# Two 64-column tiles for every matmul of the expert and last stages of a four-stage transformer kernel

## The chip, the cores and the metric

The kernel runs on one core of one Trainium2 chip. The metric is the device time of one execution in microseconds (us). Device times are given as the median of the runs.

## What is computed

Two layers on 128 samples of 93 tokens (16 image patches and 77 text tokens) with 64 features. All in fp32 at the interface. In short:

```python
h = tok(x, W, b)                       # patches of 16 x 16 x 3, 128 images -> (128, 16, 64)
h = concat([h, txt], axis=1)           # 93 tokens of 64 features, 128 samples
h = h + window_attention(layernorm(h)) # windows of 64 tokens, 8 heads of 8, 93 padded to 128
h = h + top2_of_8_experts(layernorm(h))# gate x @ Wg, experts 64 -> 256 (gelu) -> 64
h = h + rwkv_attention(layernorm(h))
h = h + shared_and_top2_of_4(layernorm(h)) # shared 64-64-128-64, experts 64-128-64-64 (relu)
```

`window_attention` cuts each sample, padded from 93 to 128 tokens, into windows of 64. The gates pick the two best of 8 (or 4) experts and weigh them by a softmax of two. Each stage adds its result to `h`.

## The kernel before

The residual `h` stays in SBUF as [93 tokens, 128 samples, 64]. Four stages follow one another: attention (with the patch embedding), experts, time mixing, and the last stage (shared and expert MLPs). Each works through 32 groups of GB = 4 samples. T = 93 tokens, so a group has N = 372 columns. Every engine has its own program, a software pipeline of steps: in step i it works on several groups at once at different points (group i+2, i+1, i, i-1), in an order written out by hand in its `steps`. Engines meet through counting semaphores. Nothing is planned at run time; what delays one instruction delays all behind it on its engine.

**Numbers.** TensorE products that need precision use fp32, and each is carried out in two passes over the moving columns, two records in the profile. Where the moving data was split beforehand the kernel uses f16: the layer-normed input is a high and a low f16 half stacked on 128 partitions (`norm_parts`), and the weights have a `_hi` and a `_lo` tensor, so that a product is two f16 matmuls with 128 rows.

**Names and lines.**
- `Norm.turn` (L310): per group four f16 transposes of [93, 128] norm parts to [128, 93] columns; `columns` on ScalarE (L705, L1265, L1705) copies them to `xt`.
- `Gate.multiply` (L981): gate logits; per sample and weight half one matmul with stationary `xt` (93 columns) and E = 8 or 4 moving columns: 8 per group. VectorE reads them from L995 on. `Gate.turn` (L1109) transposes the gate weights, `Gate.place` (L1114) copies them.
- Attention: `scores` (L572, L576), `gather` (L658, L663), `project`, `queries_keys` (L619), then on ScalarE `place_keys` (L715) and `copy_gathered` (L771). `project` starts with the bias products L587 and L589 (stationary `onesh`, 96 columns, moving 256 columns), then for each of four samples a fp32 product with a stationary of 64 columns to partitions 0 to 63 (L594) and one of 32 columns to partitions 64 to 95 (L596).
- Experts: CH = 16 chunks of 128 hidden features. `first` (L1158) makes a chunk with two f16 matmuls, stationary 128 columns, moving 372. `spread` (L1169) spreads a gate weight over 128 partitions. `second` (L1179) multiplies a weighed chunk with a stationary of 64 columns, twice: samples 0 and 1 to partitions 0 to 63, samples 2 and 3 to partitions 64 to 127, 186 moving columns each. `biases` (L1188) is like it in f16. `turn_outputs` (L1200) does two fp32 transposes of 93 columns. ScalarE applies gelu (L1242), VectorE weighs (L1291). In a step TensorE goes four times through: four `first`, one `spread`, four `second`, one `spread`, with one of output turn, norm turn, gate product, gate turn between.
- Last stage: `first` (L1571, f16, 128 columns), `second` (L1588, 64 columns twice; L1591, 128 columns), `spread` (L1600), `third` (L1612 to L1621, 64 columns twice), `turn_outputs` (L1632), and the same `Norm.turn`, `Gate.turn` and `Gate.multiply`.

The time mixing stage is not touched.

Of the kernel before, what the change touches and what calls it, by code (L numbers as in the profile page):

```python
# [15 lines left out]
D = 64  # L16
# [3 lines left out]
GB = 4  # L20
# [11 lines left out]
TP = 96  # L32
# [83 lines left out]

class Core:
# [36 lines left out]
    def half(self, i):  # L154

        return self.bank[i][:, :].bitcast(F16)

# [5 lines left out]
class Norm:  # L163
# [141 lines left out]
    def turn(self, pe, g, p, out):  # L305

        k = self.k
        pe.wait_ge(self.lo, g + 1)
        for b in range(GB):
            last = self.nc.tensor.transpose(out[:, b * TE:b * TE + T], k.xs[:, p, b, :], k.ch("identh")[0:T, 0:T])  # L310
        last.then_inc(self.tr, 1)
# [177 lines left out]
def embed_and_attend(k, *inputs):  # L489
# [8 lines left out]
    with ExitStack() as ctx:  # L498
# [53 lines left out]
        def _(pe):  # L552
# [11 lines left out]
            def scores(g, p):  # L564
# [3 lines left out]
                for q in range(2):  # L568
                    pe.wait_ge(s_km, 2 * g + q + 1)

                    wait(pe, s_sub, 3 * (g - 1) + q + 1)
                    nc.tensor.matmul(bank[S0 + q][:, :], qd[:, p, q, 0:2 * WIN],  # L572
                                     km[:, p, q, :, 0:WIN], start=True, stop=True).then_inc(s_s, 1)
# [7 lines left out]
            def project(g, p):  # L581
                if not exists(g):
# [16 lines left out]
                last.then_inc(s_y, 1)  # L599

            def columns(g, p):
# [4 lines left out]
                n.turn(pe, g, p, k.half(XV))  # L606
# [39 lines left out]
            def gather(g, p):  # L646
# [4 lines left out]
                wait(pe, s_oe, g)  # L651
                if isinstance(g, int) and SECOND < g <= SECOND + 4:

                    pe.wait_ge(em.s_tok, g - SECOND + 1)
                for q in range(2):
                    pe.wait_ge(s_pe, 3 * g + q + 1)
                    for j in range(4):
                        nc.tensor.matmul(bank[O][32 * j:32 * j + 32, q * 128:(q + 1) * 128], v0[:, p, q, j, :, :].rearrange("p s f -> p (s f)"),  # L658
                                         p0[:, p, q, j * 128:(j + 1) * 128], start=True, stop=True)
                pe.wait_ge(s_pe, 3 * g + 3)  # L660
                for q in range(2):
                    for j in range(2):
                        last = nc.tensor.matmul(bank[O][64 * j:64 * j + 64, 256 + q * 64:256 + (q + 1) * 64],  # L663
# [33 lines left out]
        def _(act):  # L697
            def columns(g, p):
                if not exists(g):
# [6 lines left out]
                                     k.turned(XV), ACT.Copy).then_inc(s_xt, 1)  # L706
# [237 lines left out]
class Gate:  # L944
# [176 lines left out]
def mix_experts(k):  # L1121
# [7 lines left out]
    with ExitStack() as ctx:  # L1129
# [19 lines left out]
        def _(pe):  # L1149
            def first(g, r, c):  # L1150
# [6 lines left out]
                for m, w in enumerate((k.hi["w1"], k.lo["w1"])):  # L1157
                    last = nc.tensor.matmul(bank[HB + c % 4][:, 0:N], w[:, c * 128:(c + 1) * 128], xt[:, r, :],  # L1158
                                            start=m == 0, stop=m == 1)
                last.then_inc(s_h, 1)  # L1160

            def spread(g, p, e):
# [6 lines left out]
                nc.tensor.matmul(bank[WB + e % 2][:, 0:N], sel[:, e, :], gate.wt[:, p, :], start=True, stop=True).then_inc(s_wb, 1)  # L1169
# [724 lines left out]
```

## Time and profile before

| | us |
|---|---|
| median of 3 runs | 1213.39 |
| lowest | 1213.17 |
| highest | 5447.44 |
| the profiled execution | 1213.65 |
| its span, first to last instruction | 1211.8 |
| TensorE busy | 1069.9 (88%) |
| VectorE busy | 997.0 (82%) |
| ScalarE busy | 757.9 (63%) |
| GpSimd busy | 535.0 (44%) |
| mean granted TensorE clock | 0.971 of full |

The highest run is a single one far off the other two. In the profile, PE is TensorE (PEld its weight loads), DVE VectorE, ACT ScalarE, POOL GpSimd. The shape `128*64 128x186` reads: stationary of 128 rows and 64 columns, moving operand of 128 rows and 186 columns. A matmul's length in the records is its latency; consecutive ones overlap, so the distance between starts tells what one costs. The stages lie at about 30 to 380 us (attention), 380 to 830 us (experts), 830 to 980 us (time mixing) and 980 to 1212 us (last stage).

### The profile page before, as it was taken

What the parts mean: (1) busy time and instruction counts of PE and PEld (TensorE: products, weight loads), DVE (VectorE), ACT (ScalarE), POOL (GpSimd) and SP (SyncE); (2) the same over time, 40 slices, a digit from 0 to 9 for tenths busy, and PEclk for the clock granted to TensorE, in tenths of its full rate; (3) what the DMA queues carried; (4) which work ended last, traced back from release to release, by engine and by line L of the source; (5) the groups of instructions that cost most, each with busy time, mean ns of one, the idle gap of its engine ahead of it and who ended that gap; (6) DMA issues with size and microseconds to landing.
All of it is one profiled execution on the core that took longest, in us unless ns stands there. A gap on an engine that the chain in (4) does not pass through costs nothing. (4 is left out here: it accounts for less than half of the span.)

```text
span 1211.8 us, 34237 instructions
## 1 busy us (share of the span) xinstructions
PE 1069.9 (88%) x9474; PEld 672.7 (56%) x9474; DVE 997.0 (82%) x3522; ACT 757.9 (63%) x1971; POOL 535.0 (44%) x975
## 2 busy tenths in 40 slices
PE   2788888888877999999999999997777779999997
PEld 1355444444444666666666666666566635455553
DVE  1888999999996887878878788877999968888884
ACT  1476777777773666666666666664444447777774
POOL 1766777777762222222222222214555524444442
PEclk9699999999997999999999999998999979999999
DMA  5600000000000000000000000000000000000000
GB/s 187 227 6 6 1 0 0 0 0 0 1 2 1 2 2 2 0 1 1 1 1 1 1 1 1 2 2 1 1 0 0 1 1 16 15 13 16 13 15 18
DMA packets 6750, 16.87 MB, mean 14 GB/s; under 512 B 2630, under 2 KB 5606, under 8 KB 5862
## 3 DMA queue, kind: packets, MB, share of 16 engines
q1 hardware_dynamic: 6080, 15.69, 3.9%
q8 instruction: 33, 0.54, 0.2%
q14 instruction: 61, 0.50, 0.1%
q10 hardware_dynamic: 576, 0.13, 0.0%
HBM read 12.25 MB, written 3.05 MB: 13 GB/s over the span
## 5 line engine op out<-in xcount | busy, mean ns | idle before, releaser
L1291 DVE TENSOR_TENSOR e_weighed<-e_hidden,bank 128x372 f32<-128x372 f32 x512 | 272.9, 534 | 53.0 <-PE bank L1169 24.5
L1242 ACT ACTIVATE e_hidden<-bank,consts 128x372 f32<-128x372 f32 x512 | 256.8, 573 | 82.2 <-PE bank L1158 82.1
L1179 PE MATMUL bank<-e_weighed,consts 128*64 128x186 f32 x2048 | 191.2, 328 | 0.7
L302 POOL TENSOR_TENSOR norm_parts<-normed,norm_parts 93x256 f16<-93x256 f32 x128 | 87.3, 682 | 187.4 <-DVE norm_parts L284 184.6
L1158 PE MATMUL bank<-e_xt,w_hi 128*128 128x372 f16 x512 | 163.0, 323 | 0.0
L1158 PE MATMUL bank<-e_xt,w_lo 128*128 128x372 f16 x512 | 162.8, 322 | 0.0
L1179 PEld LDWEIGHTS bank<-e_weighed,consts 128*64 128x64 f32 x2048 | 134.9, 136 | 43.4 <-issue 16.9
L251 POOL TENSOR_TENSOR rstd<-var_eps,neghalf 93x4 f32<-93x4 f32 x128 | 129.3, 1010 | 10.0
L247 POOL TENSOR_TENSOR var_eps<-variances,eps 93x4 f32<-93x4 f32 x128 | 28.4, 222 | 227.4 <-DVE variances L235 226.9
L814 POOL TENSOR_TENSOR a_kmask<-a_k,consts 128x752 f32<-128x752 f32 x64 | 91.4, 1449 | 53.7 <-ACT a_k L715 53.7
L209 DVE BATCH_NORM_STATS2 stats<-residual 93x6 f32 (+1 forms) x512 | 84.1, 211 | 20.2 <-DMA residual<-tokens 19.8
L823 POOL TENSOR_TENSOR a_e<-a_e,a_rsum 128x512 f32<-128x512 f32 (+1 forms) x96 | 89.9, 951 | 11.2 <-DVE a_rsum L891 11.2
L572 PE MATMUL bank<-a_kmask,a_q 128*128 128x512 f32 x128 | 67.0, 647 | 25.0 <-ACT a_q L726 22.8
L1169 PE MATMUL bank<-e_wt,consts 128*128 128x372 f16 x256 | 83.6, 328 | 3.0 <-DVE e_weighed L1291 3.0
L1682 ACT ACTIVATE m_h<-bank,consts 128x372 f32<-128x372 f32 x96 | 54.9, 571 | 36.0 <-PE bank L1588 18.5
L272 DVE TENSOR_TENSOR normed<-centred,rstd 93x256 f32<-93x256 f32 x128 | 63.9, 499 | 13.1 <-POOL rstd L251 9.8
L1158 PEld LDWEIGHTS bank<-e_xt,w_lo 128*128 128x128 f16 x512 | 50.4, 98 | 29.1 <-issue 0.6
L1158 PEld LDWEIGHTS bank<-e_xt,w_hi 128*128 128x128 f16 x512 | 50.3, 98 | 23.6 <-issue 0.5
L294 ACT ACTIVATE norm_parts<-normed 93x256 f16<-93x256 f32 x96 | 39.7, 413 | 36.8 <-DVE normed L272 36.6
L1736 DVE TENSOR_SCALAR m_h<-bank,consts 128x372 f32<-128x372 f32 x64 | 38.7, 605 | 28.4 <-PE bank L1571 27.2
L223 DVE TENSOR_TENSOR means_squares<-stats 93x8 f32<-93x8 f32 x128 | 59.4, 464 | 1.8
L1502 DVE RECIPROCAL t_inv<-t_den 93x256 f32<-93x256 f32 x32 | 56.0, 1749 | 0.1
(217 smaller groups left out, 2690.1 us busy)
## 6 DMA issues: line engine op xcount, KB each, us to landing
pixels<-in_x SPq DMA_DIRECT2D x4, 1536.0 KB, 8.6
out<-residual SPq DMA_DIRECT2D x32, 93.0 KB
residual<-in_txt SPq DMA_DIRECT2D x2, 1232.0 KB
consts<-in_f SPq DMA_DIRECT2D x1, 2446.5 KB, 23.2
consts<-in_f SPq DMA_DIRECT2D x1, 500.5 KB, 3.9
residual<-tokens SPq DMA_DIRECT2D x12, 32.0 KB, 2.1
consts<-in_f SPq DMA_DIRECT2D x1, 376.0 KB, 14.8
residual<-tokens ACTq DMA_DIRECT2D x4, 32.0 KB, 3.2
```

The source lines that it names most:

```text
L209: self.nc.vector.bn_stats(k.stats[:, p, b, :], k.H[:, rows(g, b), :]).then_inc(n.bn, 1)
L251: self.nc.gpsimd.tensor_tensor(k.rstd[:, p, :], k.vareps[:, p, :], k.neghalf[:, :], ALU.pow).then_inc(n.rstd, 1)
L272: self.nc.vector.tensor_tensor(k.xn[:, p, :, :], k.xc[:, p, :, :], k.rstd[:, p, :].unsqueeze(2).broadcast_to([T, GB, D]), ALU.mult).then_i ...
L302: self.nc.gpsimd.tensor_tensor(k.xs[:, p, :, D:2 * D], k.xn[:, p, :, :], k.xs[:, p, :, 0:D], ALU.subtract).then_inc(n.lo, 1)
L572: nc.tensor.matmul(bank[S0 + q][:, :], qd[:, p, q, 0:2 * WIN], km[:, p, q, :, 0:WIN], start=True, stop=True).then_inc(s_s, 1)
L814: nc.gpsimd.tensor_tensor(km[:, p, q, :, :], ks[:, p, q, :].unsqueeze(1).broadcast_to([128, HEADS, T + 1]), k.c("hmask").unsqueeze(2).broa ...
L823: nc.gpsimd.tensor_tensor(e, e, rs[:, p, part, :].unsqueeze(2).broadcast_to([128, HEADS, w]), ALU.mult).then_inc(s_p, 1)
L1158: last = nc.tensor.matmul(bank[HB + c % 4][:, 0:N], w[:, c * 128:(c + 1) * 128], xt[:, r, :], start=m == 0, stop=m == 1)
L1169: nc.tensor.matmul(bank[WB + e % 2][:, 0:N], sel[:, e, :], gate.wt[:, p, :], start=True, stop=True).then_inc(s_wb, 1)
L1179: last = nc.tensor.matmul(bank[YB][s * D:(s + 1) * D, 0:N // 2], w2[:, c, :], wh[:, c % RING, s * (N // 2):(s + 1) * (N // 2)], start=c == ...
L1242: nc.scalar.activation(hid[:, c % RING, :], bank[HB + c % 4][:, 0:N], ACT.Gelu, bias=b1[:, c:c + 1], scale=1.0 / WS0).then_inc(s_g, 1)
L1291: nc.vector.tensor_tensor(wh[:, c % RING, :], hid[:, c % RING, :], bank[WB + c // 2 % 2][:, 0:N], ALU.mult).then_inc(s_z, 1)
```

## The change

`halves(m)` names two column ranges, 0 to 63 and 64 to m. In the expert and last stages every matmul with a stationary of more than 64 columns becomes two, one for each range, which write partitions 0 to 63 and 64 upward. Transposes there (and `Norm.turn` of attention, through the new `turn_by_halves`) become plain products with the identity; their output in PSUM is fp32 in place of f16, without padding, and the copies read it through `columns` instead of `turned`. In attention the scores are split likewise. The gathered values are laid out sample by sample with 96 columns, and the projection takes them by `halves(96)`, its bias products too. The transposes of the probabilities, `queries_keys`, `values` and the time mixing stage stay as they are. The core of the diff, with a heading line (@@) ahead of each function:

```diff
+def halves(m=128):
+    return slice(0, D), slice(D, m)
...
+    def turn_by_halves(self, pe, g, p, out):
...
+        for b in range(GB):
+            for s in halves():
+                last = self.nc.tensor.matmul(out[s, b * T:(b + 1) * T], k.xs[:, p, b, s], k.ch("identh")[0:T, 0:T],
+                                             start=True, stop=True)
...
@@ attention, scores
-                    nc.tensor.matmul(bank[S0 + q][:, :], qd[:, p, q, 0:2 * WIN],
-                                     km[:, p, q, :, 0:WIN], start=True, stop=True).then_inc(s_s, 1)
+                    for s in halves():
+                        last = nc.tensor.matmul(bank[S0 + q][s, :], qd[:, p, q, s],
+                                                km[:, p, q, :, 0:WIN], start=True, stop=True)
+                    last.then_inc(s_s, 1)
...
@@ attention, project
-                nc.tensor.matmul(bank[TB_][0:TP, 0:GB * D], k.ch("onesh"), k.hi["pb"][:, :].unsqueeze(1).broadcast_to([128, GB, D]),
-                                 start=True, stop=False)
-                nc.tensor.matmul(bank[TB_][0:TP, 0:GB * D], k.ch("onesh"), k.lo["pb"][:, :].unsqueeze(1).broadcast_to([128, GB, D]),
-                                 start=False, stop=True)
+                for m, w in enumerate((k.hi["pb"], k.lo["pb"])):
+                    for t in halves(TP):
+                        nc.tensor.matmul(bank[TB_][t, 0:GB * D], k.ch("onesh")[:, t],
+                                         w[:, :].unsqueeze(1).broadcast_to([128, GB, D]), start=m == 0, stop=m == 1)
                 for b in range(GB):
-                    q, s = b // 2, b % 2
-                    y = bank[TB_][:, b * D:(b + 1) * D]
-                    nc.tensor.matmul(y[0:WIN], ot[:, p, q * 128 + s * WIN:][:, 0:WIN], k.c("wp")[:, s * D:(s + 1) * D],
-                                     start=False, stop=True, skip_group_check=True)
-                    last = nc.tensor.matmul(y[WIN:TP], ot[:, p, 256 + q * 64 + s * 32:][:, 0:32],
-                                            k.c("wp")[:, s * D:(s + 1) * D], start=False, stop=True,
-                                            skip_group_check=True)
+                    s = b % 2
+                    for t in halves(TP):
+                        last = nc.tensor.matmul(bank[TB_][t, b * D:(b + 1) * D], ot[:, p, b * TP:(b + 1) * TP][:, t],
+                                                k.c("wp")[:, s * D:(s + 1) * D], start=False, stop=True,
+                                                skip_group_check=True)
...
@@ attention, gather
+                o = bank[O][:, 0:GB * TP].rearrange("p (b t) -> p b t", b=GB)
-                        nc.tensor.matmul(bank[O][32 * j:32 * j + 32, q * 128:(q + 1) * 128], v0[:, p, q, j, :, :].rearrange("p s f -> p (s f)"),
+                        nc.tensor.matmul(o[32 * j:32 * j + 32, 2 * q:2 * q + 2, 0:WIN], v0[:, p, q, j, :, :].rearrange("p s f -> p (s f)"),
...
@@ Gate.multiply
-                last = self.nc.tensor.matmul(out[0:T, b * self.E:(b + 1) * self.E], xt[:, b * T:(b + 1) * T],
-                                             w[:, 0:self.E], start=m == 0, stop=m == 1)
+                for s in halves(T):
+                    last = self.nc.tensor.matmul(out[s, b * self.E:(b + 1) * self.E], xt[:, b * T:(b + 1) * T][:, s],
+                                                 w[:, 0:self.E], start=m == 0, stop=m == 1)
...
@@ Gate.turn
-            last = self.nc.tensor.transpose(out[:, b * TE:b * TE + T], self.parts[:, b, :], self.k.ch("identh")[0:T, 0:T])
+            for s in halves():
+                last = self.nc.tensor.matmul(out[s, b * T:(b + 1) * T], self.parts[:, b, s], self.k.ch("identh")[0:T, 0:T],
+                                             start=True, stop=True)
...
@@ experts, first (the last stage's first likewise)
-                    last = nc.tensor.matmul(bank[HB + c % 4][:, 0:N], w[:, c * 128:(c + 1) * 128], xt[:, r, :],
-                                            start=m == 0, stop=m == 1)
+                    for s in range(2):
+                        last = nc.tensor.matmul(bank[HB + c % 4][s * D:(s + 1) * D, 0:N],
+                                                w[:, c * 128 + s * D:c * 128 + (s + 1) * D], xt[:, r, :],
+                                                start=m == 0, stop=m == 1)
...
@@ experts, spread (the last stage's likewise)
-                nc.tensor.matmul(bank[WB + e % 2][:, 0:N], sel[:, e, :], gate.wt[:, p, :], start=True, stop=True).then_inc(s_wb, 1)
+                for s in range(2):
+                    last = nc.tensor.matmul(bank[WB + e % 2][s * D:(s + 1) * D, 0:N], sel[:, e, s * D:(s + 1) * D],
+                                            gate.wt[:, p, :], start=True, stop=True)
+                last.then_inc(s_wb, 1)
...
@@ experts, turn_outputs (the last stage's likewise, into TB_)
-                    last = nc.tensor.transpose(bank[XB][0:T, b * 128:(b + 1) * 128], yt[:, p, b * T:(b + 1) * T], k.c("ident"))
+                    for t in halves(T):
+                        last = nc.tensor.matmul(bank[XB][t, b * 128:(b + 1) * 128], yt[:, p, b * T:(b + 1) * T][:, t],
+                                                k.c("ident"), start=True, stop=True)
...
@@ last stage, second, shared layer (j == 2)
-                    last = nc.tensor.matmul(at[:, 0:N], k.c("fw2s"), h1[:, 0, :], start=True, stop=True)
+                        w, h = k.c("fw2s")[:, s * D:(s + 1) * D], h1[:, 0, :]
+                    last = nc.tensor.matmul(at[s * D:(s + 1) * D, 0:N], w, h, start=True, stop=True)
```

## Rows read from the trace of the kernel before

**Rows 1.** Busy time of each engine in attention, expert and last stage (columns: window, engines, clock)
```profile
220.00:380.00 160.00, 131.73 (x1202) 76.39 (x1202) 142.81 (x379) 105.80 (x298) 107.08 (x116) 0.97 0.00 1
450.00:750.00 300.00, 296.45 (x2764) 200.26 (x2762) 243.79 (x879) 198.06 (x440) 72.29 (x198) 1.00 0.00 1
990.00:1150.00 160.00, 156.06 (x1303) 81.05 (x1303) 131.50 (x699) 119.59 (x281) 73.31 (x208) 1.00 0.05 14
```

**Rows 2.** Line views of L587, L1188, L1617: first and last start
```profile
L587 PE MATMUL bank<-pb_hi,consts x32: 310/310/446, 57.8 to 371.0; 128*96 128x256 f16 x32
...
L1188 PE MATMUL bank<-e_wt,b_hi x64: 243/243/243, 399.9 to 819.2; 128*64 128x186 f16 x64
...
L1617 PE MATMUL bank<-m_wt,fb_hi x64: 243/243/243, 994.6 to 1205.4; 128*64 128x186 f16 x64
```

**Rows 3.** TensorE timeline, expert step (start us, length us, what)
```profile
599.74 0.32 PE L1169 MATMUL bank<-e_wt,consts 128*128 128x372 f16 x1
599.99 1.48 PE L1179 MATMUL bank<-e_weighed,consts 128*64 128x186 f32 x16
601.40 0.33 PE L1169 MATMUL bank<-e_wt,consts 128*128 128x372 f16 x1
...
602.06 0.32 PE L1158 MATMUL bank<-e_xt,w_hi 128*128 128x372 f16 x1
602.22 0.32 PE L1158 MATMUL bank<-e_xt,w_lo 128*128 128x372 f16 x1
```

**Rows 4.** The same timeline, output transposes and gate product
```profile
606.25 0.38 PE L1200 MATMUL bank<-consts,e_yt 128*93 128x128 f32 x2
606.48 0.32 PE L1169 MATMUL bank<-e_wt,consts 128*128 128x372 f16 x1
...
612.83 0.17 PE L981 MATMUL bank<-g0w_hi,e_xt 128*93 128x8 f16 x1
...
613.17 0.32 PE L1169 MATMUL bank<-e_wt,consts 128*128 128x372 f16 x1
```

**Rows 5.** TensorE timeline, last stage
```profile
1064.52 0.32 PE L1571 MATMUL bank<-m_xt,fw_lo 128*128 128x372 f16 x1
1064.77 0.85 PE L1588 MATMUL bank<-m_h,consts 128*64 128x372 f32 x4
1065.55 0.33 PE L1571 MATMUL bank<-m_xt,fw_hi 128*128 128x372 f16 x1
...
1066.91 0.33 PE L1600 MATMUL bank<-m_wt,consts 128*128 128x372 f16 x1 [0.23 <-ACT m_wt L1114]
...
1070.41 0.25 PE L1617 MATMUL bank<-m_wt,fb_hi 128*64 128x186 f16 x2
...
1070.58 0.80 PE L1621 MATMUL bank<-m_h2w,consts 128*64 128x186 f32 x8
```

**Rows 6.** ScalarE timeline, attention (in brackets the idle time before it)
```profile
217.45 0.42 ACT L715 ACTIVATE a_k<-bank,consts 128x186 f32<-128x186 f32 x1 [2.63 <-PE bank L619]
...
223.85 0.58 ACT L771 ACTIVATE a_ot<-bank,consts 128x384 f32<-128x384 f32 x1
```

**Rows 7.** TensorE in attention's timeline: `project` and the next queries
```profile
214.50 0.31 PE L587 MATMUL bank<-pb_hi,consts 128*96 128x256 f16 x1 [0.26 <-ACT a_ot L771]
...
214.65 0.27 PE L589 MATMUL bank<-pb_lo,consts 128*96 128x256 f16 x1
...
214.85 0.33 PE L594 MATMUL bank<-consts,a_ot 128*64 128x64 f32 x2
...
215.11 0.30 PE L596 MATMUL bank<-consts,a_ot 128*32 128x64 f32 x2
...
215.34 0.33 PE L594 MATMUL bank<-consts,a_ot 128*64 128x64 f32 x2
...
216.80 0.28 PE L619 MATMUL bank<-a_xt,qkvw_hi 128*64 128x186 f16 x2
```

**Rows 8.** Waits, expert stage 450 to 750 us (us in total, times, longest)
```profile
DVE e_logits L995 <- PE bank L981: 21.6, 22, 1.0
```

More of the change, by code:

```diff
@@ L156, in half, with columns @@
         return self.bank[i][:, :].bitcast(F16)
+    def columns(self, i):
+        return self.bank[i][:, 0:N].rearrange("p (b t) -> p b t", b=GB)
     def turned(self, i):
@@ L605, in columns @@
                 wait(pe, s_ve, VE * (g - 1))
-                n.turn(pe, g, p, k.half(XV))
+                n.turn_by_halves(pe, g, p, bank[XV])
             def queries_keys(g, p):
@@ L662, in gather @@
                     for j in range(2):
-                        last = nc.tensor.matmul(bank[O][64 * j:64 * j + 64, 256 + q * 64:256 + (q + 1) * 64],
+                        last = nc.tensor.matmul(o[64 * j:64 * j + 64, 2 * q:2 * q + 2, WIN:TP],
                                                 v1[:, p, q, 2 * j:2 * j + 2, :, :].rearrange("p j s f -> p (j s f)"),
@@ L705, in columns @@
                 nc.scalar.activation(xt[:, p, :].rearrange("p (b t) -> p b t", b=GB),
-                                     k.turned(XV), ACT.Copy).then_inc(s_xt, 1)
+                                     k.columns(XV), ACT.Copy).then_inc(s_xt, 1)
             def place_keys(g, p):
@@ L1209, in steps @@
                         wait(pe, gate.s_dve, gate.OPS * (i + 2) + 1 if exists(i + 2) else gate.OPS * (i + 1) + 1)
-                        gate.turn(pe, i + 1, k.half(XB))
+                        gate.turn(pe, i + 1, bank[XB])
                     for j in range(BATCH):
@@ L1219, in steps @@
                         wait(pe, n.added, i)
-                        n.turn(pe, i + 2, p, k.half(XB))
+                        n.turn_by_halves(pe, i + 2, p, bank[XB])
                     if b == 2 and exists(i + 2):
@@ L1255, in steps @@
                         wait(act, s_y2, i)
-                        gate.place(act, i + 1, q, k.turned(XB))
+                        gate.place(act, i + 1, q, k.columns(XB))
                     gelu(i if c < CH else i + 1, p if c < CH else q, c % CH)
@@ L1264, in steps @@
                         wait(act, gate.s_log, i - 1)
-                        nc.scalar.activation(columns_of(xt[:, (r + 2) % 4, :]), k.turned(XB), ACT.Copy).then_inc(s_xt, 1)
+                        nc.scalar.activation(columns_of(xt[:, (r + 2) % 4, :]), k.columns(XB), ACT.Copy).then_inc(s_xt, 1)
             pipeline(act, steps, -2, 4, NG - 4, ring=4)
@@ L1570, in first @@
                 for m, w in enumerate((k.hi["fw1"], k.lo["fw1"])):
-                    last = nc.tensor.matmul(bank[H1B + j % 2][:, 0:N], w[:, c * 128:(c + 1) * 128], xt[:, p, :],
-                                            start=m == 0, stop=m == 1)
+                    for s in range(2):
+                        last = nc.tensor.matmul(bank[H1B + j % 2][s * D:(s + 1) * D, 0:N],
+                                                w[:, c * 128 + s * D:c * 128 + (s + 1) * D], xt[:, p, :],
+                                                start=m == 0, stop=m == 1)
                 last.then_inc(s_h1, 1)
@@ L1585, in second @@
                 at = bank[H2B + j % 2]
-                if j < 2:
-                    for s in range(2):
-                        last = nc.tensor.matmul(at[s * D:(s + 1) * D, 0:N], w2e[:, 2 * j + s, :], h1[:, 1 + 2 * j + s, :],
-                                                start=True, stop=True)
-                else:
-                    last = nc.tensor.matmul(at[:, 0:N], k.c("fw2s"), h1[:, 0, :], start=True, stop=True)
+                for s in range(2):
+                    if j < 2:
+                        w, h = w2e[:, 2 * j + s, :], h1[:, 1 + 2 * j + s, :]
+                    else:
+                        w, h = k.c("fw2s")[:, s * D:(s + 1) * D], h1[:, 0, :]
+                    last = nc.tensor.matmul(at[s * D:(s + 1) * D, 0:N], w, h, start=True, stop=True)
                 last.then_inc(s_h2, 1)
@@ L1599, in spread @@
                 wait(pe, s_z, 2 * g + j)
-                nc.tensor.matmul(bank[WB][:, 0:N], sel[:, j, :], gate.wt[:, p, :], start=True, stop=True).then_inc(s_wb, 1)
+                for s in range(2):
+                    last = nc.tensor.matmul(bank[WB][s * D:(s + 1) * D, 0:N], sel[:, j, s * D:(s + 1) * D],
+                                            gate.wt[:, p, :], start=True, stop=True)
+                last.then_inc(s_wb, 1)
             def third(g, p):
@@ L1631, in turn_outputs @@
                 for b in range(2):
-                    last = nc.tensor.transpose(bank[TB_][0:T, b * 128:(b + 1) * 128], yt[:, p, b * T:(b + 1) * T], k.c("ident"))
+                    for t in halves(T):
+                        last = nc.tensor.matmul(bank[TB_][t, b * 128:(b + 1) * 128], yt[:, p, b * T:(b + 1) * T][:, t],
+                                                k.c("ident"), start=True, stop=True)
                 last.then_inc(s_ytr, 1)
@@ L1645, in steps @@
                     wait(pe, n.added, i - 2)
-                    gate.turn(pe, i - 1, k.half(TB_))
+                    gate.turn(pe, i - 1, bank[TB_])
                 if exists(i + 1):
                     wait(pe, gate.s_dve, gate.OPS * i + 1)
-                    n.turn(pe, i + 1, q, k.half(XB))
+                    n.turn_by_halves(pe, i + 1, q, bank[XB])
                 first(i, p, 4)
@@ L1698, in steps @@
                     wait(act, s_y, i - 2)
-                    gate.place(act, i - 1, q, k.turned(TB_))
+                    gate.place(act, i - 1, q, k.columns(TB_))
                 if exists(i + 1):
@@ L1704, in steps @@
                     wait(act, gate.s_log, i)
-                    nc.scalar.activation(columns_of(xt[:, q, :]), k.turned(XB), ACT.Copy).then_inc(s_xt, 1)
+                    nc.scalar.activation(columns_of(xt[:, q, :]), k.columns(XB), ACT.Copy).then_inc(s_xt, 1)
                 first(i, p, 4)
```

3 lines of the change are left out of this document (added).

## The prediction

> **What bounds the kernel now.** I read the windows by stage first, then the distance between steps, then TensorE's timeline inside one step of each changed stage. The windows [rows 1] show an expert stage in which TensorE is busy 296 of 300 us, a last stage with 156 of 160, and an attention stage with 132 of 160, where VectorE has 143. A busy TensorE proves little, since the records of pipelined matmuls overlap, so I go by starts. The steps are even [rows 2]: from the first to the last of 32 groups the starts lie 31 steps apart, that is 13.5 us a step in the experts (399.9 to 819.2), 6.8 us in the last stage (994.6 to 1205.4) and 10.1 us in attention (57.8 to 371.0).
>
> In the experts the starts follow one another with nothing but stream time and a fixed extra at some places [rows 3]. Two f16 matmuls of 372 columns start 0.16 us apart (602.06, 602.22), 0.42 ns a column. An fp32 matmul is issued as two passes, which is why counts of fp32 rows are double those of the code; the transposes are one pass. Two transposes of 128 fp32 columns take 0.23 us [rows 4], 0.86 ns a column. The sixteen L1179 (four chunks, two halves, two passes, 186 columns) would be 16 x 0.16 = 2.5 us one by one, but the next line starts 1.41 us after them: two 64-column tiles run side by side, 8 pairs of 0.157. So the sum is 1.26 us, and 0.15 is left over; at the entry the start lies 0.25 behind the L1169 ahead of it instead of 0.16, another 0.09. Both sit where the weights go from 128 columns to 64 and back: 0.24 us a round trip. A step's plain streams are 32 x 0.157 (L1158) + 8 x 0.157 (L1169) + 32 pairs x 0.157 (L1179) + 0.16 (biases) + 0.23 (output transposes) + 0.33 (two turns) + 0.35 (gate product) = 12.4 us; with 4 round trips 13.4 us, the measured step. TensorE's own time is the bound here, and there is no slack to hide an addition.
>
> The last stage is the same with 6.86 us: three round trips of about 0.25 (1064.77 to 1065.55 is 0.78 where two pairs of 372 fp32 columns are 0.63; entry 0.25 instead of 0.16), and one wait of 0.23 us shown idle on the gate weights [rows 5].
>
> Attention is a loop through ScalarE. It is busy without a break from the key copy at 217.45 to the copy of the gathered values (223.85, 0.58 long), then waits 2.63 us for TensorE [rows 6]. TensorE in that time does `project`, which begins when that copy ends, and then the next queries and keys. `project` is 2.30 us long (214.50 to 216.80) [rows 7]; it lies wholly on the path, and what is added to it or taken from it moves the step one for one.
>
> **What the change does to each.**
>
> *128-column products as two 64-column halves.* Needed: that f16 halves run side by side. The trace shows two pairs of 186 f16 columns in 0.17 us (1070.41 to 1070.58) [rows 5], 0.08 a pair, the price of one. So L1158, L1169, L1571, L1591, L1600 and the scores cost the same as now; 0. Turns with identity: 4 pairs of 93 columns at about 0.04, like the four transposes now; 0. (Bounds: 0, and 0.1 a step for weight loads that show.) ScalarE reads the same count of elements from fp32 PSUM instead of f16; 0.
>
> *Round trips removed.* 4 x 0.24 = -1.0 us in an expert step, 3 x 0.25 = -0.8 in a last step. In attention those that go (scores to the window tail, scores to the turn) are before `project`, ahead of which TensorE sits idle for 0.26 us anyway [rows 7]; 0.
>
> *But the halves of 93 and of 96 are not 64 and 64.* `halves(T)` gives 64 and 29 columns, `halves(TP)` 64 and 32. The kernel has that case already: `project` alternates a 64-column weight (L594) and a 32-column weight (L596) at partitions 0 and 64. They write different partitions, so they could run side by side; the trace shows that they do not [rows 7]. L594 x2 start 214.85, L596 x2 at 215.11, L594 again at 215.34. Two passes of 64 fp32 columns are 0.11 us; the distances are 0.26 and 0.23. So a change between a 64- and a 32-wide tile costs the same as one between 128 and 64: some 0.10 us until the array is empty, and 0.05 or 0.02 for the load that nothing covers. I take it that 29 columns are placed as a 32-wide tile, as 32 columns are and as 93 are placed with 128. Then:
>
> Gate product (L981), 8 instructions now in 0.34 us (612.83 to 613.17) [rows 4]. After: 16, wide, narrow, wide, narrow, each behind a change of tile. Wide: 0.10 empty + 0.03 (an f16 load of 64 columns, half the fp32 one) + under 0.01 stream = 0.13; narrow 0.12. Sum 8 x 0.25 = 2.0 us, so +1.65 in either stage. Lower bound of a change 0.10 (16 x 0.10 = 1.6), upper bound the whole 0.15 distance (2.4). The nearest row is L594/L596, so 2.0.
> The Trainium skill ("TensorEngine Tiling (Array Packing)", Instruction Overhead) warns of this place from another side: about 60 cycles a matmul however few columns, and no tiling of a dimension that is already small. By that alone the sixteen would be an estimated 16 x 25 ns = 0.4 us, and the total about 100 us less than I forecast; this trace has 44 ns for the present ones, and the alternation in `project` costs several times that.
>
> Output turns (L1200, L1632), 2 instructions in 0.23 us. After: fp32 products, no longer single-pass: 2 samples x (64, 29) x 2 passes = 8 passes of 0.11 = 0.88, plus 4 changes of tile (the last on leaving) of 0.12 on average = 0.47. Sum 1.35, so +1.1. (Without changes of tile 4 pairs of 0.11 = 0.43, +0.2.)
>
> `project`: bias products now 214.50 to 214.85 = 0.35 us. After: four of 256 columns, 0.107 each, alternating: 4 x (0.107 + 0.10) + 0.04 loads = 0.87, +0.5. The eight per-sample products keep the widths 64 and 32 and their order; the new `ot` layout changes addresses only. Bounds: +0.1 (halves side by side) to +0.65.
>
> **Sum.** Experts -1.0 + 1.65 + 1.1 = +1.75 a step; last stage -0.8 + 1.65 + 1.1 = +1.95; attention +0.5. Times 32: 56 + 62 + 16 = +134 us. The profiled execution took 1213.65 us (span 1211.8), as good as the median of 1213.39, so about 1348 us. Bounds of the gate product (64 steps x -0.4 to +0.4 = 26 us either way) and of the rest give 1310 to 1380.
>
> What could be late next: VectorE waits 1.0 us a step for the gate logits in the experts (21.6 us over 22) [rows 8], and the longer product makes that 2.6. It is in order, so the weighing of chunk 11 is behind that wait, and TensorE's `second` wants it. VectorE is busy 244 of 300 us [rows 1], 11.0 us a step, and 11.0 + 2.6 fits into 15.2. After the product TensorE still has one spread and three ready chunks (1.1 us) before it needs chunk 11, VectorE needs 0.15 + 0.53. Costed at 0.
>
> **Rivals.** (A) The 29-wide halves are placed as 64-wide tiles or pass beside them. Then the gate product is 8 pairs at 0.04 (0), the output turns +0.2, `project` still alternates (+0.5, its 32 columns are the measured case). 32 x (-0.8 - 0.6 + 0.5) = -29: 1184 us. For: both fit physically, and nothing here shows a 29-column weight. Against: 32 columns get the narrow tile in this very kernel. With c the mean cost of a change inside the two (20 a step and stage), the sum is 32 x (-0.9 + 40 c), so it turns to this side where c is under 0.022 us.
> (B) The logits wait does hold up TensorE: chunk 11 late, every following one late, up to the whole addition of the gate product again in the experts, 32 x 1.65 = 53: 1400 us. Against: the 0.4 us margin above.
> (C) Large f16 halves of 372 columns don't run side by side. Then L1158 and L1169 double, +6.3 us an expert step, and some +2.5 in the last: about 1630. Against: the f16 pairs of 186 and fp32 pairs of 372 do.
> (D) A change of tile is cheap where hardly anything streams, 0.05 instead of 0.125: 64 gate products x 16 x 0.075 = 77 us less, 1271. For: no row shows a change behind so short a stream. Against: the 0.10 is the same behind 256 f16 columns and 64 fp32 ones (L589 to L594, 0.20 for 0.107 of stream) [rows 7].
>
> **Chances.** The forecast 0.77, A 0.10, B 0.04, C 0.02, D 0.07. The range takes the forecast's own bounds, stretched toward D and B: 1265 to 1400. Within 2% (1189 to 1238, about what can be told from no change) only a mix of A and D ends, 0.04; faster 0.07; slower 0.89.
>
> **What would show it.** Expert step near 15.2 us, last step near 8.8, attention 10.5. In the gate product starts 0.12 to 0.13 apart; L1179's entry 0.16 behind the spread and its exit without the 0.1. ScalarE's wait for the keys 3.1 instead of 2.6. Starts of the gate product in pairs under 0.01 apart would make the forecast wrong and A right; a first-layer pair wider than 0.16 would mean C; TensorE idle before `second` would mean B.

## The result and the profile after

The changed kernel takes 1372.21 us (median of 4 runs, 1365.43 to 1378.77) against 1214.67 us (median of 4, the single run of 5447 us among them); the ratio is 1.130, with a 95% interval of 1.122 to 1.138. It is 13% slower. The profiled execution took 1365.43 us. The forecast was 1348 us.

The page of the profile after (span; busy time; the instruction queue of part 3: packets, MB, share):

```profile
span 1363.6 us, 41149 instructions
...
PE 1206.7 (88%) x12930; PEld 830.8 (61%) x12930; DVE 993.9 (73%) x3522; ACT 749.2 (55%) x1971; POOL 533.5 (39%) x975
...
q8 instruction: 70, 1.15, 0.4%
```

TensorE has 12930 matmuls instead of 9474 and is busy 137 us longer, while the other engines do what they did. The line views that answer to [rows 2] hold the first and last start over 32 groups in attention, experts and last stage:

```profile
L609 PE MATMUL bank<-pb_hi,consts x64: 282/290/297, 54.4 to 386.5; 128*64 128x256 f16 x32, 128*32 128x256 f16 x32
...
L1215 PE MATMUL bank<-e_wt,b_hi x64: 243/243/243, 418.0 to 898.1; 128*64 128x186 f16 x64
...
L1651 PE MATMUL bank<-m_wt,fb_hi x64: 242/243/362, 1079.2 to 1356.9; 128*64 128x186 f16 x64
```

The distance from first to last has grown from 313 to 332 us in attention, from 419 to 480 in the experts and from 211 to 278 in the last stage: 146 of the 152 us between the two profiled executions. The rest lies in the stretches between the stages.

TensorE's timeline of one expert step, which answers to [rows 3, 4], starts with pairs of the first layer. A merged row counts both forms of a kind, wide and narrow, and shows the form of the first:

```profile
700.12 0.33 PE L1181 MATMUL bank<-e_xt,w_hi 128*64 128x372 f16 x2
700.28 0.33 PE L1181 MATMUL bank<-e_xt,w_lo 128*64 128x372 f16 x2
700.44 0.28 PE L1001 MATMUL bank<-g0w_hi,e_xt 128*64 128x8 f16 x2
700.65 0.30 PE L1001 MATMUL bank<-g0w_lo,e_xt 128*64 128x8 f16 x2
...
702.28 0.35 PE L1194 MATMUL bank<-e_wt,consts 128*64 128x372 f16 x2
702.46 1.43 PE L1206 MATMUL bank<-e_weighed,consts 128*64 128x186 f32 x16
703.72 0.33 PE L1194 MATMUL bank<-e_wt,consts 128*64 128x372 f16 x2
...
708.30 1.41 PE L1228 MATMUL bank<-consts,e_yt 128*64 128x128 f32 x8
709.64 0.35 PE L1194 MATMUL bank<-e_wt,consts 128*64 128x372 f16 x2
```

The gate product (L1001), eight rows of two, takes from 700.44 to 702.28, 1.84 us instead of 0.34. Each row of two is a 64- and a 29-column matmul and lies 0.23 behind the last: not a pair side by side, but two one after the other with a change of tile behind each. The output turns (L1228) take 1.34 us instead of 0.23. The pairs of the first layer (L1181) are 0.16 apart, as one 128-column matmul was. The round trips are gone: L1194 to L1206 at 703.72, 16 passes of L1206 in 1.26 us and not 1.41. One expert step is 15.07 us (13.43 before), one of the last stage 8.99 (6.86), one of attention 10.49 (9.97). Here and below a step is the median of the 31 distances between the starts of one line in successive groups; the first and last starts that the line views show hold the longer steps too.

Attention's `project`, which answers to [rows 7]:

```profile
221.59 0.51 PE L609 MATMUL bank<-pb_hi,consts 128*64 128x256 f16 x2 [0.55 <-ACT a_ot L790]
222.03 0.51 PE L609 MATMUL bank<-pb_lo,consts 128*64 128x256 f16 x2
222.47 2.02 PE L614 MATMUL bank<-consts,a_ot 128*64 128x64 f32 x16
224.42 0.28 PE L637 MATMUL bank<-a_xt,qkvw_hi 128*64 128x186 f16 x2
```

It is 2.83 us instead of 2.30: two rows of bias products at 0.44 each, where two matmuls took 0.35 together, and the same 1.95 for the per-sample products. ScalarE's wait for the keys, [rows 6], has grown from 2.63 by as much:

```profile
214.58 0.41 ACT L734 ACTIVATE a_k<-bank,consts 128x186 f32<-128x186 f32 x1 [3.17 <-PE bank L637]
```

The steps of the last stage give back less than they should. Its two spreads share a PSUM bank, and the weight load of the second waits until VectorE has read the first (`m_h2w`), before and after the change:

```profile
1080.65 0.10 PEld L1600 LDWEIGHTS bank<-m_wt,consts 128*128 128x128 f16 x1 [0.52 <-ACT m_wt L1114]
...
1081.69 0.10 PEld L1600 LDWEIGHTS bank<-m_wt,consts 128*128 128x128 f16 x1 [0.58 <-DVE m_h2w L1744]
```

```profile
1192.34 0.11 PEld L1632 LDWEIGHTS bank<-m_wt,consts 128*64 128x64 f16 x2 [0.52 <-ACT m_wt L1136]
...
1193.32 0.11 PEld L1632 LDWEIGHTS bank<-m_wt,consts 128*64 128x64 f16 x2 [0.59 <-DVE m_h2w L1780]
```

From the first spread to the second it is 1.04 us before and 0.99 after: the round trip between them, gone like the others, gave back 0.05.

Not foreseen: the expert steps in which TensorE's loop jumps back. Five of the 31 step distances are not 15.07 but 19.9, 21.5, 20.5, 15.7 and 15.7 us; before, the same five were 14.5 instead of 13.43. TensorE's timeline at the first, then the windows of the 60 us ahead of it, of the 15 us around it and of the time right behind the idle stretch (the last three columns are granted clock, DMA share and GB/s):

```profile
493.57 0.32 PE L1194 MATMUL bank<-e_wt,consts 128*64 128x372 f16 x2
497.12 0.52 PE L1181 MATMUL bank<-e_xt,w_hi 128*64 128x372 f16 x2 [3.23 <-issue]
497.43 0.52 PE L1181 MATMUL bank<-e_xt,w_lo 128*64 128x372 f16 x2
497.74 0.53 PE L1181 MATMUL bank<-e_xt,w_hi 128*64 128x372 f16 x2
```

```profile
430.00:490.00 60.00, 60.00 (x752) 46.18 (x750) 44.02 (x160) 35.88 (x80) 13.08 (x36) 1.00 0.01 2
493.00:508.00 15.00, 11.77 (x127) 8.15 (x123) 8.06 (x29) 6.92 (x16) 3.27 (x9) 0.89 0.02 4
497.00:500.00 3.00, 2.88 (x18) 1.75 (x18) 0.97 (x4) 1.83 (x5) 0.37 (x1) 0.50 0.02 5
```

TensorE is idle for 3.23 us and waits for nothing that the profile shows ("issue"). Then successive pairs of 372 f16 columns are 0.31 us apart and no longer 0.16: behind the idle time the granted clock is 0.50, that is 1.2 GHz instead of 2.4, which costs the rest of the extra 4.8 us.

### The profile page after: what moved, and what is told of

It reads as the page before. It is cut to its first block and busy times, and to the rows that moved or that the text cites. A ratio compares the mean times of both kernels' runs of the same rounds, so it can differ in the third digit from the quotient of the medians.

```text
span 1363.6 us, 41149 instructions
## 1 busy us (share of the span) xinstructions
PE 1206.7 (88%) x12930; PEld 830.8 (61%) x12930; DVE 993.9 (73%) x3522; ACT 749.2 (55%) x1971; POOL 533.5 (39%) x975
## 5 line engine op out<-in xcount | busy, mean ns | idle before, releaser
L1206 PE MATMUL bank<-e_weighed,consts 128*64 128x186 f32 x2048 | 183.8, 321 | 0.8 <-DVE e_weighed L1320 0.7
L1181 PE MATMUL bank<-e_xt,w_hi 128*64 128x372 f16 x1024 | 165.8, 327 | 10.6 <-issue 10.6
L1181 PE MATMUL bank<-e_xt,w_lo 128*64 128x372 f16 x1024 | 165.6, 327 | 0.0
L1206 PEld LDWEIGHTS bank<-e_weighed,consts 128*64 128x64 f32 x2048 | 142.6, 137 | 20.2 <-DVE e_weighed L1320 2.4
L217 DVE BATCH_NORM_STATS2 stats<-residual 93x6 f32 (+1 forms) x512 | 84.1, 210 | 18.9 <-DMA residual<-tokens 18.6
L1718 ACT ACTIVATE m_h<-bank,consts 128x372 f32<-128x372 f32 x96 | 54.7, 570 | 64.9 <-PE bank L1622 64.7
L591 PE MATMUL bank<-a_kmask,a_q 128*64 128x512 f32 x256 | 64.9, 628 | 24.8 <-ACT a_q L745 24.8
L1194 PE MATMUL bank<-e_wt,consts 128*64 128x372 f16 x512 | 84.8, 329 | 0.2
L1622 PE MATMUL bank<-m_h,consts 128*64 128x372 f32 x384 | 79.5, 492 | 0.3 <-DVE m_h L1772 0.3
L1181 PEld LDWEIGHTS bank<-e_xt,w_hi 128*64 128x64 f16 x1024 | 58.6, 112 | 32.8 <-issue 11.5
L1709 ACT ACTIVATE m_h<-bank,consts 128x372 f32<-128x372 f32 x96 | 54.5, 567 | 40.0 <-PE bank L1601 39.9
L1181 PEld LDWEIGHTS bank<-e_xt,w_lo 128*64 128x64 f16 x1024 | 58.7, 112 | 22.6
L614 PE MATMUL bank<-consts,a_ot 128*64 128x64 f32 (+1 forms) x512 | 65.5, 241 | 0.0
```

Source lines behind the costliest of these rows:

```text
L217: self.nc.vector.bn_stats(k.stats[:, p, b, :], k.H[:, rows(g, b), :]).then_inc(n.bn, 1)
L1181: last = nc.tensor.matmul(bank[HB + c % 4][s * D:(s + 1) * D, 0:N], w[:, c * 128 + s * D:c * 128 + (s + 1) * D], xt[:, r, :], start=m == 0 ...
L1194: last = nc.tensor.matmul(bank[WB + e % 2][s * D:(s + 1) * D, 0:N], sel[:, e, s * D:(s + 1) * D], gate.wt[:, p, :], start=True, stop=True)
L1206: last = nc.tensor.matmul(bank[YB][s * D:(s + 1) * D, 0:N // 2], w2[:, c, :], wh[:, c % RING, s * (N // 2):(s + 1) * (N // 2)], start=c == ...
L1622: last = nc.tensor.matmul(at[s * D:(s + 1) * D, 0:N], w, h, start=True, stop=True)
L1718: nc.scalar.activation(h2[:, p, c, :], bank[H2B + j % 2][:, 0:N], ACT.Relu, bias=fb2[:, c:c + 1]).then_inc(s_a2, 1)
```

## The experiments

All four of the first set are the changed kernel with one thing altered, run on one chip.

**The gate product padded.** The halves stay, but the second takes 64 columns.

```diff
-                for s in halves(T):
-                    last = self.nc.tensor.matmul(out[s, b * self.E:(b + 1) * self.E], xt[:, b * T:(b + 1) * T][:, s],
...
+                for s in halves():
+                    last = self.nc.tensor.matmul(out[s, b * self.E:(b + 1) * self.E], xt[:, b * T:b * T + 128][:, s],
...
-        xt = k.sb("e_xt", [128, 4, N], F16)
+        xw = k.sb("e_xt", [128, 4, N + 35], F16)
+        xt = xw[:, :, 0:N]
```

The last stage's `xt` is widened in the same way. The columns that are added are set to zero once.

> The changed kernel, with the second half of the gate product taken 64 columns wide (64 to 127) instead of 29: it reads on into the next sample, its extra outputs are never read. Theory (each change between a 64- and a 32-wide tile empties the array): the sixteen products fall from 1.84 us to eight pairs of about 0.04, 0.35 us; 64 x -1.5 = -95 us, to about 1277 us, with the starts in pairs under 0.01 us apart. Rival (a small product costs about 0.11 us in 64-column mode whatever stands beside it): no change, 1372 us.

Measured: 1263.58 us, ratio to the kernel before 1.043 (1.036 to 1.050), 109 us less than the changed kernel's median. TensorE's timeline, the first pairs and the spread behind the last:

```profile
629.91 0.17 PE L1001 MATMUL bank<-g0w_hi,e_xt 128*64 128x8 f16 x2
629.94 0.17 PE L1001 MATMUL bank<-g0w_lo,e_xt 128*64 128x8 f16 x2
...
630.16 0.32 PE L1195 MATMUL bank<-e_wt,consts 128*64 128x372 f16 x2
```

Eight pairs in 0.25 us. More columns in the weights, and the product is seven times faster. The steps fell to 13.51 and 7.41 us (-1.56, -1.58). The line views:

```profile
L1216 PE MATMUL bank<-e_wt,b_hi x64: 243/243/243, 420.9 to 849.7; 128*64 128x186 f16 x64
...
L1654 PE MATMUL bank<-m_wt,fb_hi x64: 242/243/243, 1025.6 to 1254.4; 128*64 128x186 f16 x64
```

The change of tile is the cost; the rival falls. The steps make 31 x 3.14 = 97 us. Another 6 us come from the jumps of TensorE's loop, of which two (18.9 and 18.6 us) are long here and three in the changed kernel; the rest of the 109 is within the scatter of the two kernels' runs (1365 to 1379, 1256 to 1273).

**The output turns padded**, in the same way (`yt` widened by 35 columns).

```diff
-                    for t in halves(T):
-                        last = nc.tensor.matmul(bank[XB][t, b * 128:(b + 1) * 128], yt[:, p, b * T:(b + 1) * T][:, t],
+                    for t in halves():
+                        last = nc.tensor.matmul(bank[XB][t, b * 128:(b + 1) * 128], yw[:, p, b * T:b * T + 128][:, t],
```

> The changed kernel, with the second half of the output turns 64 columns wide instead of 29. Theory: eight passes and four changes of tile, 1.34 us, become four pairs of 0.107, 0.43 us; 64 x -0.9 = -58 us, about 1314 us. Rival (the two passes of an identity product are what costs, not the change of tile): eight passes at 0.107 one by one stay 0.86 us, 64 x -0.5 = -31, about 1341 us.

Measured: 1307.94 us, ratio 1.080 (1.076 to 1.084), 64 us less. The turn takes 0.43 us, the steps are 14.15 and 8.03. TensorE's timeline:

```profile
662.00 0.60 PE L1229 MATMUL bank<-consts,e_yt 128*64 128x128 f32 x8
662.43 0.32 PE L1195 MATMUL bank<-e_wt,consts 128*64 128x372 f16 x2
```

So most of the 1.1 us was the alternation; the second pass of the identity product costs the 0.2 us that are left.

**The projection padded.** `onesh` and `ot` are widened, `halves(TP)` becomes `halves()`.

```diff
-                    for t in halves(TP):
+                    for t in halves():
...
-                        last = nc.tensor.matmul(bank[TB_][t, b * D:(b + 1) * D], ot[:, p, b * TP:(b + 1) * TP][:, t],
+                        last = nc.tensor.matmul(bank[TB_][t, b * D:(b + 1) * D], ot[:, p, b * TP:b * TP + 128][:, t],
```

> The changed kernel, with the attention projection (bias and products) 64 columns wide in the second half instead of 32. Theory: project falls from 2.8 us to about 0.7 (0.21 bias, eight pairs of passes at 0.054, one load). Through ScalarE's loop alone the step would fall from 10.5 to 8.4 us; VectorE is busy about 9.0 us a step and should end the fall there: 32 x -1.5 = -48, about 1324 us, with VectorE no longer waiting on the projection. Rival (project lies beside other work): under 10 us gained, 1365 us or more. If nothing else bounds: 32 x -2.1 = -67, 1305 us.

Measured: 1316.74 us, ratio 1.087 (1.081 to 1.092), 55 us less. `project` is 0.71 us long:

```profile
219.52 0.30 PE L609 MATMUL bank<-pb_hi,consts 128*64 128x256 f16 x2 [0.54 <-ACT a_ot L790]
...
220.23 0.25 PE L637 MATMUL bank<-a_xt,qkvw_hi 128*64 128x186 f16 x2
```

The steps came down by 1.7 us on average, most of them to 8.6 to 9.5 us, and not by the whole 2.1. In the window (window, PE, PEld, DVE, ACT, POOL) VectorE is now busy 91 of 100 us and GpSimd 84. That VectorE ends the fall is argued from this, not shown; ScalarE still waits up to 1.1 us a step for the keys.

```profile
220.00:320.00 100.00, 75.36 (x1008) 47.00 (x1004) 91.38 (x270) 80.28 (x224) 84.48 (x91) 1.00 0.00 1
```

**The order turned round.** The same narrow matmuls, all wide ones first.

```diff
-        for b in range(GB):
-            for m, w in enumerate(self.w):
-                for s in halves(T):
+        for s in halves(T):
+            for b in range(GB):
+                for m, w in enumerate(self.w):
```

Likewise in `turn_outputs` (t outside, b inside) and in `project` (bias and products of one half, then of the other).

> The changed kernel with the same narrow halves (29 and 32 columns) but the order turned round in gate product, output turns and projection: first all the 64-wide ones, then all the narrow ones, so that a call changes tile twice instead of 16, 4 and 11 times. Nothing else differs. Theory (the number of changes counts): gate product 0.75 us instead of 1.84, output turns 1.1 instead of 1.34, project 1.55 instead of 2.8; 64 x -1.1 + 64 x -0.24 + 32 x -1.25 = -126, about 1246 us. Rival (each narrow matmul is slow by itself): no change, 1372 us.

Measured: 1226.01 us, ratio 1.011 (1.007 to 1.015), 146 us less, from the order of the same matmuls alone. The steps are 13.59, 7.52 and, in attention, 9.25 us, which makes 31 x (1.48 + 1.47 + 1.24) = 130 us; two long jumps instead of three and the scatter of the runs are the rest. TensorE's timeline:

```profile
661.32 1.15 PE L1227 MATMUL bank<-consts,e_yt 128*64 128x128 f32 x8
662.40 0.35 PE L1193 MATMUL bank<-e_wt,consts 128*64 128x372 f16 x2
...
668.27 0.17 PE L1000 MATMUL bank<-g0w_hi,e_xt 128*64 128x8 f16 x1
...
668.49 0.17 PE L1000 MATMUL bank<-g0w_lo,e_xt 128*64 128x8 f16 x1
668.60 0.18 PE L1000 MATMUL bank<-g0w_hi,e_xt 128*29 128x8 f16 x1
...
668.79 0.17 PE L1000 MATMUL bank<-g0w_lo,e_xt 128*29 128x8 f16 x1
668.88 0.35 PE L1193 MATMUL bank<-e_wt,consts 128*64 128x372 f16 x2
```

Eight wide matmuls are 0.03 us apart (668.27 to 668.49), the first narrow one is 0.11 behind, eight narrow ones follow at 0.027, and the spread is 0.09 behind the last: 0.61 us. I had expected 0.75; the wide ones take 0.03 each where I had gone by the 0.04 of the 93-column ones. A narrow matmul in a row of its like costs no more than a wide one; this settles the question that `pad_gate` leaves (whether padding helped by another way than the change of tile). The output turns are 1.08 us.

**All three paddings.**

> The three paddings at once: gate product, output turns and attention projection all 64 columns wide in both halves, so that no 32-wide tile is left in them. Theory: the steps add up, experts 15.07 - 1.56 - 0.92 = 12.6 us, last stage 8.99 - 1.58 - 0.96 = 6.45, attention about 8.8; 1365 - 31 x (2.48 + 2.54) - 54 = 1155 us, faster than the kernel before by some 5%. Rival: with TensorE 0.8 us a step below the kernel before, VectorE (11 us a step in the experts, 5.7 in the last stage) holds it, and the experts stay near 13.4: 1180 us.

Measured: 1158.97 us, ratio 0.958 (0.956 to 0.960). It is faster than the kernel before, and the steps add up from their parts. The expert step is 12.58 us and the last one 6.46:

```profile
L1218 PE MATMUL bank<-e_wt,b_hi x64: 243/243/244, 359.9 to 775.0; 128*64 128x186 f16 x64
...
L1658 PE MATMUL bank<-m_wt,fb_hi x64: 242/243/362, 948.8 to 1149.5; 128*64 128x186 f16 x64
```

VectorE does not hold it; the rival falls.

**The expert stage of TensorE written out**, in the changed kernel:

```diff
-            pipeline(pe, steps, -2, 2, NG - 6, ring=4)
+            for i in range(-2, NG + 1):
+                steps(i, i % 4)
```

> The changed kernel with TensorE's program of the expert stage written out over all 34 steps, without its loop; nothing else. In the changed kernel the step that holds a jump back took 19.9, 21.5, 20.5, 15.7 and 15.7 us instead of 15.07. Theory (the longer loop body no longer stays in the instruction memory and is fetched again at the jump, and the clock falls behind the wait): written out, all steps are 15.07 us, 1372 - 18 = about 1354 us. Rival (something else in those steps, the other engines' loops): no change.

Measured: 1359.48 us (1356.41 to 1360.38), ratio 1.123 (1.120 to 1.126), 13 us less than the changed kernel's median. From first to last group the experts take 464.9 us instead of 480.1:

```profile
L1215 PE MATMUL bank<-e_wt,b_hi x64: 243/243/243, 423.1 to 888.0; 128*64 128x186 f16 x64
```

The long steps are gone; five of 15.5 to 15.8 are left, as the other engines still have their loops. The instruction queue moved no less than in the changed kernel, 73 packets against 70. What is gone is TensorE's idle time behind its jumps.

**The loop twice as long, in the kernel before.** `pipeline` takes the number of steps in its loop body as an argument.

```diff
-            pipeline(pe, steps, -2, 2, NG - 6, ring=4)
+            pipeline(pe, steps, -2, 2, NG - 6, ring=4, UNROLL=8)
```

> The kernel before, with TensorE's expert loop of 8 steps a turn instead of 4: twice the body, 2 jumps instead of 5, the same matmuls. Theory (the body's length decides): the instruction queue moves packets during the stage where it moved none, and the steps with a jump cost several us more than 13.43 instead of 1.1; two of them at 5 make 10 instead of 5.5, about 1217 us, 0.4% more. Rival (a jump costs 1.1 us whatever the body): 2.2 instead of 5.5, 1210 us.

Measured: 1216.48 us, ratio 1.0043 (1.0028 to 1.0059), no tiling changed. The instruction queue moved this, where the kernel before had 33 packets and 0.54 MB:

```profile
q8 instruction: 57, 0.93, 0.3%
```

The two steps with a jump of TensorE were 15.6 and 17.2 us long instead of 14.5, the other three stayed at 14.5 to 14.6. So the 1.1 us of the kernel before is not TensorE's own jump, as I had assumed, and the fetch comes on top of it. By the trace's packets, the kernel before moved none on that queue between 460 and 745 us; this one moved one about every 11 us all through. The traces of the six kernels that run the body of 188 matmuls a step in a loop say the same (the changed one, the four of the first set and the one with all three paddings). Of their 30 steps with a jump, 19 are 4.6 to 6.8 us longer than the rule and each of these has packets in it; the other 11 are 0.5 to 1.4 us longer and have none. That the body is longer than what can be kept is the reading that fits; how long is too long was not measured beyond this, that the kernel of the next experiment, with 134 matmuls a step, moved no packets between 475 and 796 us.

**The gate product alone split, in the kernel before.**

The edit is the part `Gate.multiply` of the change, with `halves`, and nothing else.

> The kernel before with one part of the change alone: the gate product in halves of 64 and 29 columns in both stages, everything else with 128 columns and transposes as it was. Theory: 1.84 us of alternation plus one change of tile on entry instead of 0.34, +1.6 us a step in either stage, 64 x 1.6 = +102, about 1315 us, 8.5% slower. If the loss needed the surroundings of the whole change (64-wide neighbours, longer loop body), it would be much less: under 1260 us.

Measured: 1312.34 us, ratio 1.084 (1.082 to 1.087). Three lines of the program cost 8.4% by themselves. The steps are 15.06 and 8.47, +1.63 and +1.61, that is the 1.50 of the gate product and a change of tile on the way in, since its neighbours have 128 columns here:

```profile
L1193 PE MATMUL bank<-e_wt,b_hi x64: 243/243/243, 400.5 to 867.6; 128*64 128x186 f16 x64
...
L1622 PE MATMUL bank<-m_wt,fb_hi x64: 243/243/243, 1047.8 to 1305.2; 128*64 128x186 f16 x64
```

**The first layer back at 128 columns**, in the written-out kernel.

```diff
-                    for s in range(2):
-                        last = nc.tensor.matmul(bank[HB + c % 4][s * D:(s + 1) * D, 0:N],
-                                                w[:, c * 128 + s * D:c * 128 + (s + 1) * D], xt[:, r, :],
-                                                start=m == 0, stop=m == 1)
+                    last = nc.tensor.matmul(bank[HB + c % 4][:, 0:N], w[:, c * 128:(c + 1) * 128], xt[:, r, :],
+                                            start=m == 0, stop=m == 1)
```

> The changed kernel, TensorE's expert stage written out (1359 us), and in it the first layer back at 128 columns in one matmul instead of two halves; spread and all else stay halves. It puts four round trips between 128 and 64 columns back into each expert step. Theory: 4 x 0.24 = +1.0 us a step, 15.07 to 16.0, +31 us, about 1390 us. Rival (the halves themselves cost or gain something, by their loads or by doubling the instructions): a step of 15.07, 1360 us, or beyond 16.3.

Measured: 1384.78 us, ratio 1.145 (1.139 to 1.150), 25 us more than `straight`, with a step of 16.00 us.

```profile
L1213 PE MATMUL bank<-e_wt,b_hi x64: 243/243/243, 418.3 to 909.2; 128*64 128x186 f16 x64
```

This is the gain of the change, shown by itself: 0.93 us a step, four round trips. From first to last group it is 491 us against 465, 26 of the 31 us expected; the steps at the other engines' jumps have no extra here.

**Paddings and written-out experts together.**

> The kernel with all three paddings, and TensorE's expert stage written out without a loop. The paddings alone still have five steps of 17.7 to 19.1 us where the others take 12.58, 28 us together; written out, the changed kernel kept five extras of 0.5 to 0.8 us. Theory: 1159 - 28 + 3 = about 1134 us, 6.4% faster than the kernel before. Rival (the fetch shows elsewhere, as the written-out program must be fetched too): 1150 us or more.

Measured: 1138.52 us (1137.01 to 1139.08), ratio 0.940 (0.936 to 0.944): 6% faster than the kernel before, 17% faster than the changed one. The five steps are 14.1 to 14.3 us where 12.56 is the rule, so 8 us remain where 3 were expected.

```profile
L1218 PE MATMUL bank<-e_wt,b_hi x64: 243/243/244, 361.1 to 756.6; 128*64 128x186 f16 x64
```

## Why the prediction came out as it did

*TensorE bounds the experts and the last stage, and a chain through ScalarE holds attention.* Right for every addition: each showed in the step, and ScalarE's wait for the keys rose to 3.17 us (forecast 3.1). One saving of the last stage did not show, as the next point says.

*Halves of 64 and 64 cost nothing, round trips of 0.24 us vanish.* Right in the experts: a pair of f16 halves is 0.16 us, and `straight_wide_first` put 0.93 us a step back where 1.0 was forecast. In the last stage three round trips were taken at 0.25 us each. Two are gone in full, but the one between the two spreads gave back 0.05, as the second spread waits for VectorE there. The prediction saw the wait for the gate weights and not this one.

*29 columns are placed as a narrow tile, and each change of tile empties the array.* Right, and it is the cause: shown by `pad_gate`, `order_all` and `b_gate`. The Trainium skill says the same in "TensorEngine Tiling (Array Packing)", Key Properties: changing the tiling mode, not just the tile, drains TensorE. The trace agrees, and puts 0.10 us and the uncovered load on it, the same between 64 and 32 as between 128 and 64. Behind 8 moving columns it is hardly less: the sixteen of the gate product are 0.115 us apart on average where the forecast had 0.125 and case D 0.05, and in `order_all`, where the matmuls in a row are 0.03 apart, 0.11 lies between the last wide start and the first narrow one. So case D fell too.

*Gate product +1.65.* Sized a little high: it is +1.50 (1.84 us, forecast 2.0). A couple of wide and narrow takes 0.23, not 0.25.

*Output turns +1.1, `project` +0.5.* Right: +1.11 and +0.53.

*Step sums.* Experts +1.64 (forecast +1.75), attention +0.52 (+0.5), last stage +2.13 (+1.95). In the last stage the parts give +1.50 + 1.11 - 0.75 = +1.86. Of the other 0.27, 0.20 is the round trip that gave back 0.05 and not 0.25, and the first matmuls behind the output turns and the gate product are 0.05 and 0.03 us longer than in the kernel before.

*The sum, 134 us.* Measured 152 in the profiled execution and 158 by the medians. The missing term is the instruction fetch at TensorE's loop jumps: the five steps cost 18 us over the rule instead of 5.5 before, 12.5 us in all. I had counted instructions only as TensorE's time and not as something to be fetched; the page had the queue in part 3, and the packets by time would have shown that the kernel before moved none of them through most of the expert stage. The steps that were forecast come to 31 x (1.64 + 0.52 + 2.13) = 133 us, nearly the sum of the prediction, as the experts' error of size and that of the last stage cancel. The other 6 us lie mainly between the stages. Attention and the last stage also have a few irregular steps (12.0 and 13.6 us, and 9.7 to 10.0 us). They lie in stretches of a lower granted clock (0.88 and 0.91 in the windows below, the last column but two), where the kernel before kept 1.00 (60 to 350 us and 990 to 1200 us); what brings it down there was not tried:

```profile
103.40:117.10 13.70, 12.09 (x117) 8.08 (x117) 8.95 (x24) 7.54 (x22) 7.26 (x8) 0.88 0.03 7
1079.00:1089.00 10.00, 9.89 (x98) 6.09 (x96) 5.77 (x31) 5.22 (x13) 3.85 (x11) 0.91 0.04 12
```

*Rivals.* A fell with the first trace (0.23 a couple, where the padded pairs take 0.03); what it would have brought the paddings of gate product and output turns show, -109 and -64 us. B fell: VectorE waits 2.3 us a step for the logits (39.2 us in 17 waits from 425 to 700 us) instead of 1.0, and yet TensorE stood idle for only 0.8 us in all ahead of `second` (busy time, mean ns of one, idle time before):

```profile
L1206 PE MATMUL bank<-e_weighed,consts 128*64 128x186 f32 x2048 | 183.8, 321 | 0.8 <-DVE e_weighed L1320 0.7
```

C fell: pairs of 372 f16 columns are 0.16 us apart.

## What to carry to other kernels

Count the changes of tile shape in the order in which TensorE takes its matmuls, each at 0.10 us and the load behind it, and look at the remainder of every split: 93 = 64 + 29 alternates two shapes, 93 padded to 128 does not, and costs less although it computes more. Where the remainder must stay narrow, do all the wide ones first. And where a change doubles the instructions in a loop, look at the instruction queue's packets around its jumps: a body that is fetched again at its jump made steps here 1 to 6 us longer, and writing the loop out saved 13 and 20 us (`straight`, `pad_all_straight`).

## What was not expected of the hardware

Side by side, small matmuls are cheaper than one after the other: sixteen of 8 moving columns took 0.25 us in eight pairs (`pad_gate`), 16 ns each, where eight narrow ones in a row took 27 ns each (`order_all`). The Trainium skill's floor of about 60 cycles a matmul ("TensorEngine Tiling (Array Packing)", Instruction Overhead) gives an estimated 25 ns at 2.4 GHz: the trace comes near it for the narrow ones in a row and shows less for pairs.

The fetch is not regular: in the changed kernel the steps at the first three jumps are 4.8 to 6.4 us longer and those at the last two 0.6 and 0.7, which is what the other engines' loops alone leave in `straight` (0.5 to 0.8). From 682 us on its queue moves no packets for 130 us, though the loop is the same. Why, was not tried.

Nor is it the whole of the scatter of 13 us between the changed kernel's runs. Two written-out kernels have a scatter of 4 us (`straight`) and 2 us (`pad_all_straight`), but the third, `straight_wide_first`, has 12; `pad_all`, whose five jumps are all long, has 2. Within the changed kernel the two longest runs have the lowest mean granted clocks (0.961 and 0.959 against 0.966 and 0.963), as within `straight_wide_first` (0.960 and 0.961 against 0.968 and 0.967). What sets the clock apart from run to run stays open.
